# Feed-forward's first norm moved within the last slots of local attention

### What is the reference?

```python
h = shift_token(x)                       # second half of the features comes from the token before
q, k, v = split(h @ wqkv, 3)
q, k = rotary_xpos(l2norm(q) * qs, l2norm(k) * ksc)
x = x + local_attention(q, k, v) @ wo    # windows of 64, each looks at itself and the one before
h = shift_token(x)
mu = h.mean(-1, keepdims=True)
var = h.var(-1, keepdims=True)
h = (h - mu) / sqrt(var + 1e-05) * lg + lb
h = h @ w1 + b1
a, g = split(h, 2)
x = x + (a * gelu(g)) @ w2 + b2
```

### What does the change do?

The upper half of the norm on ScalarE moves from the end of slot `NT + 1` to the end of slot `NT + 2`. The statistics on VectorE move from the end of slot `NT` into slot `NT + 1`, behind the last tile's maximum. The power on GpSimd, the shift and the lower half on VectorE keep their places.

```diff
@@ scalar (ACT)
-                    if n == NT + 1:
+                    if n == NT + 2:
                         qf["ln"].apply_act(act, L * NB, lambda t: [HB[:, t, HALF:D]], lambda t: [SHB[0][:, t, :]])\
                           .then_inc(qf["hb"].sem, 1)
@@ vector (DVE)
                         dve.tensor_reduce(mx[:, :], SCH, AX, ALU.max, negate=True).then_inc(q["nmx"].sem, 1)
+                    if n == NT + 1:
+                        dve.wait_ge(qf["shd"][0].sem, L * NB * 16 + 32)
+                        qf["ln"].stats(dve, L * NB, lambda t: [S[:, t, 0:HALF], SHB[0][:, t, :]])
                     if has(n, 1):
@@ vector (DVE), end of the slot
-                    if n == NT:
-                        dve.wait_ge(qf["shd"][0].sem, L * NB * 16 + 32)
-                        qf["ln"].stats(dve, L * NB, lambda t: [S[:, t, 0:HALF], SHB[0][:, t, :]])
                     if n == NT + 1:
                         qf["ln"].shift(dve, L * NB)
                         qf["ln"].apply(dve, L * NB, lambda t: [HB[:, t, 0:HALF]], lambda t: [S[:, t, 0:HALF]])\
```

### What does the profiler show before the change?

One profiled execution on the slowest core, in us unless ns is written; L12 is line 12 of the kernel. 1 busy time (PEld: TensorE's weight loads), 2 busy tenths in 40 slices (PEclk: granted clock), 3 DMA queues, 4 the chain that ended last, 5 costly groups with the idle time before them and its releaser, 6 DMA issues. The chain is left out here.

```text
span 2542.8 us, 61218 instructions
## 1 busy us (share of the span) xinstructions
PE 2355.8 (93%) x21440; PEld 1513.3 (60%) x21440; DVE 2077.4 (82%) x6003; ACT 1735.4 (68%) x4218; POOL 1397.1 (55%) x1516
## 2 busy tenths in 40 slices
PE   5599999999898999999999976999999999699997
PEld 2277777777565777777775643555555554455553
DVE  7688888888566888888886878888888885499997
ACT  6777877877445877877875675466666667366665
POOL 6777777776224777777763542233333334256655
PEclk8799999999899999999999988799999999799999
DMA  4011111111001111111110026122222220000000
GB/s 129 23 31 36 33 34 36 32 35 40 11 17 44 35 32 36 36 31 36 34 37 14 17 73 183 49 69 73 70 70 73 67 72 21 1 14 13 13 13 17
DMA packets 81189, 108.14 MB, mean 43 GB/s; under 512 B 31962, under 2 KB 57462, under 8 KB 76150
## 3 DMA queue, kind: packets, MB, share of 16 engines
q1 hardware_dynamic: 79846, 103.70, 15.6%
q10 hardware_dynamic: 1040, 0.52, 0.1%
HBM read 48.27 MB, written 16.78 MB: 26 GB/s over the span
## 5 line engine op out<-in xcount | busy, mean ns | idle before, releaser
L1522 DVE TENSOR_REDUCE maxima<-scores_a 128x1 f32<-128x512 f32 (+3 forms) x1024 | 429.9, 481 | 77.3 <-PE scores_a L1420 77.2
L1402 POOL TENSOR_SCALAR_AFFINE_SELECT probs_t<-probs_t 128x384 f32<-128x384 f32 (+1 forms) x512 | 196.5, 408 | 372.7 <-ACT probs_t L1504 372.7
L623 POOL TENSOR_TENSOR rnorm<-sumsq,mhalf 128x16 f32<-128x16 f32 x128 | 372.7, 2912 | 45.8 <-DVE sumsq L868 44.6
L1502 ACT ACTIVATE probs_t<-scores_b 128x1024 f32<-128x1024 f32 x256 | 262.2, 1024 | 169.1 <-PE scores_b L1468 169.1
L619 POOL TENSOR_TENSOR rot_a<-rot_a,rot_b 128x512 f32<-128x512 f32 x128 | 163.5, 1278 | 239.8 <-DVE rot_b L858 239.8
L1418 PE MATMUL scores_a<-k_stack,q_stack 72*128 72x512 bf16 (+3 forms) x1024 | 243.6, 314 | 9.3 <-PEq L1134 8.6
L615 POOL TENSOR_TENSOR rot_a<-rot_a,rot_b 128x512 f32<-128x512 f32 x128 | 216.3, 1690 | 0.0
L776 ACT ACTIVATE o_t<-o_ps 128x512 f32<-128x512 f32 x128 | 76.4, 597 | 189.6 <-PE o_ps L690 189.6
L1420 PE MATMUL scores_a<-mk 128*128 128x128 bf16 x1024 | 196.8, 227 | 0.0
L1468 PE MATMUL scores_b<-q_stack,k_stack 75*128 75x512 bf16 (+3 forms) x1024 | 186.4, 305 | 4.7 <-ACT probs_t L1502 4.4
L1433 PE MATMUL o_t_quad<-probs_t,values_quad 128*32 128x512 f32 (+3 forms) x2048 | 178.1, 443 | 2.6 <-POOL probs_t L1402 2.6
(11 more groups left out here) (214 smaller groups left out, 6660.8 us busy)
## 6 DMA issues: line engine op xcount, KB each, us to landing
vx<-v SPq DMA_DIRECT2D x256, 130.0 KB, 2.3
q_stack<-qk_split SPq DMA_DIRECT2D x96, 192.0 KB
k_stack<-qk_split SPq DMA_DIRECT2D x96, 192.0 KB
qk_split<-qk_parts SPq DMA_DIRECT2D x16, 768.0 KB, 4.1
out_dram<-out SPq DMA_DIRECT2D x16, 256.0 KB, 2.3
s_shifted<-S SPq DMA_DIRECT2D x32, 127.0 KB
wq<-in_L_ffn_wqkv SPq DMA_DIRECT2D x2, 768.0 KB, 5.5
q_stack<-neg_max_parts SPq DMA_DIRECT2D x96, 8.0 KB, 1.8
```

Source lines behind the costliest of these rows:

```text
L623: pool.tensor_tensor(rn[:, :], ss[:, :], mhalf[:, :], ALU.pow).then_inc(q["rn"].sem, 1)
L1402: pool.affine_select(diag, diag, [[0, n_], [1, P]], ALU.is_ge, 0.0, base=0, channel_multiplier=-1).then_inc(cut.sem, 1)
L1502: act.activation(PT[u][c][:, 0:1024], B[:, 0:1024], ACT.Exp).then_inc(ex.sem, 1)
L1522: last = dve.tensor_reduce(MX[g][:, hh % GH, i:i + 1], A[:, OFF[i]:OFF[i] + (i + 1) * P], AX, ALU.max)
```

### How long did it take before?

| | before |
|---|---|
| time, median of 3 runs | 2541.47 us (2536.43 to 2542.23) |
| time of the profiled execution | 2544.48 us |
| its span | 2542.8 us |
| PE busy | 2355.8 us (93%) |
| VectorE (DVE) busy | 2077.4 us (82%) |
| ScalarE (ACT) busy | 1735.4 us (68%) |
| GpSimd (POOL) busy | 1397.1 us (55%) |

### What was expected?

The prediction took the longest chain of waits in the last slots of local attention as the bound. Its terms summed to about 2.0 us a layer, 4 us for both (0.16%), giving 2537.5 us, range 2533 to 2542.

### Did it help?

Run time stayed within half a per cent, down by 0.47%.

The kernel with the change takes 2526.1 us (median of 10 runs, 2522.96 to 2535.73), the kernel before 2539.2 us (median of 10, 2536.39 to 2542.23). The ratio is 0.9953 with a 95% interval of 0.9941 to 0.9965: 0.47% faster, about 12 us; the two medians differ by 13.1 us. The forecast was 2537.5 us, 2533 to 2542.

A forecast was written before the change was run, and what follows sets the result against it.

The forecast's parts named there:

- A chain of waits bounds the drain, and not a busy engine: Last slots of local attention, both layers: one tile passes alone, so the longest chain of waits bounds the time.
- The last four exponentials no longer stand behind the norm, and 1.4 to 1.5 us a layer come back: Last tile on ScalarE: exponentials move 5.4 us earlier, TensorE's 1.44 us wait goes; at most 1.4 to 1.5 us return.
- The statistics moved behind the maximum give 0.4 to 0.9 us a layer: Last tile on VectorE: the first four exponentials no longer wait 0.42 us for the maximum; gain 0.4 to 0.9 us.
- The moved norm costs nothing: ScalarE, end of drain: the norm's 1.43 us fall where it waits for the last weighted sum, done before feed-forward.
- The clock is 0.51 in the middle of the drain, and other pauses can shift where it is low, by 2 or 3 us either way: TensorE, layer 0: clock 0.51 mid-drain, 0.70 in feed-forward's first slots; other pauses may shift it, 2 or 3 us either way.
- The one way to be slower was a clock that stays low longer into feed-forward: Feed-forward's opening, both layers: loss from a longer low clock exceeds the gain; about 2546 us, chance 0.02 for slower.

### Why was the prediction wrong?

The prediction had the direction and the gain from the order right and missed the size by a factor of three: about 4 us were forecast, about 12 were measured. (Of the 11.4 us between the forecast time and the measured one, another 2.3 are the starting point: the median before was 2541.47 us in three runs and 2539.2 in ten.) The main cause of the measured outcome is that TensorE keeps its full clock through the drain, the last slots of attention, and into the opening of feed-forward. With the old order left as it was and three of TensorE's pauses in each drain merely filled with unneeded transposes, the kernel was already 0.36% faster (interval 0.2 to 0.52%). By that about 9 of the 12 us are clock and the rest is order. The split is rough, as the intervals are wide (5 to 13 us for the fillers, 9 to 15 for the change), but the profiled stretches point the same way: at least 8.4 of their 13.5 us are clock.

- **A chain of waits bounds the drain, and not a busy engine.** Right. All engines do the same work before and after, and the drain went from 25.62 to 20.05 us (layer 0) and from 25.23 to 20.05 (layer 1). But TensorE's own instructions are links of that chain, and their length goes with its clock.
- **The last four exponentials no longer stand behind the norm, and 1.4 to 1.5 us a layer come back.** Close. At full clock, moving the upper half alone took layer 0's drain from 22.23 us (old order, pauses filled) to 20.58, 1.65 us. The forecast took the wait of 1.44 us from a profile at half clock; at full clock the same wait measured 1.9 us.
- **The statistics moved behind the maximum give 0.4 to 0.9 us a layer.** Right for the order: with the upper half moved, moving the statistics as well took layer 0's drain from 20.58 to 20.05 us (0.53) and layer 1's from 20.94 to 20.05 (0.89). Beside the moved upper half they are worth more in the medians (a gain of 0.29% without them, 0.47% with them, some 4.5 us, with intervals that overlap a little), and filling the pause that they shorten, in their place, gave 0.49%. The statistics moved alone gave 0.03%, which can't be told from nothing.
- **The moved norm costs nothing.** Right: in layer 0 it ran at 640.97 us, straight behind the copies, and ScalarE still waited 1.80 us for the next transposes behind it.
- **The clock is 0.51 in the middle of the drain, and other pauses can shift where it is low, by 2 or 3 us either way.** This is the step that failed. It took the low clock as a given of the drain, priced its movement as noise around zero, and put nothing for it into the sum of 4 us. In fact the change shortens one pause of TensorE in layer 0 (1.39 to 0.85 us) and takes away another (1.44 us), the clock stayed at 1.00 in all four stretches of the profile after, and this was the largest term. In layer 0 the drain had a mean clock of 0.77 and the opening of feed-forward 0.69. With the old order and filled pauses both ran at 1.00 and were 3.4 us (25.62 to 22.23) and 2.8 us (14.12 to 11.35) shorter. Layer 1's drain, at 0.80 before, was 2.3 us shorter with filled pauses (25.23 to 22.97), though its clock still fell at the end. That is at least 8.4 of the 13.5 us by which the four stretches shrank, and leaves at most 5.1 for the order, near the 4 us of the forecast.
- **The one way to be slower was a clock that stays low longer into feed-forward.** It didn't come: the opening of feed-forward ran at 1.00 in both layers, where in the profile before it did so only in layer 1.

The numbers for this step stood in the profile before. The projection took 1.91 us in the middle of the drain and 1.16 elsewhere, the output's transposes 1.12 and 0.66. These are the short ones, earlier in the same drain:

```profile
635.16 0.66 PE L690 MATMUL o_ps<-ident,o_normed 128*128 128x128 f32 x4
636.56 1.16 PE L715 MATMUL qk_ps<-wo,o_t 128*128 128x128 f32 x8 [0.31 <-ACT o_t L776]
```

An estimate that goes through the old order's chain with the short durations, made before the kernel with filled pauses was run, gave 3.0 us for the drain of layer 0, 2.3 for that of layer 1 and 2.8 for the opening of feed-forward in layer 0, about 8 us before any wait is taken away. The filled kernel measured 3.4, 2.3 and 2.8. The page "TensorE: Matmul & The Clock Gate" of the Trainium skill, in Part 1, says that the throttled state is the default and that activity releases it. By that rule a change that thickens TensorE's work should lift the clock, and the trace agrees: the granted clock of layer 0's drain went from 0.77 to 1.00.

No single pause decides. In the profile before the clock was low behind a pause of 1.39 us. With the upper half moved alone, the same instructions with the same pause ran at full clock in one execution. With the statistics moved alone, or the first pause filled alone, the clock held there in layer 0 and fell up to 5 us behind a wait of 1.9 us. The times agree best where the upper half is moved and pauses are filled as well: with the first pause filled four runs were within 2525.15 to 2527.38 us, and with the whole change and its remaining pauses filled four were within 2522.07 to 2525.3, where ten runs of the upper half alone spread over 2527.12 to 2535.84. But filling both the first pause and the wait of 1.9 us in the old order was not enough: in layer 1 the clock fell at the end of the drain (the last projection took 1.56 us instead of 1.16), and the ten runs spread over 2528.99 to 2540.55. What exactly makes the clock fall is left open by these runs. Nor was it seen where the clock fell in executions that were timed without a profile; their mean granted clock fits (0.970 to 0.972 in the runs of the change up to 2526.6 us, 0.965 to 0.966 in its three above 2531).

### What carries over to other kernels?

When a stretch of the profile shows a granted clock below 1.00, price a change to its waits twice: once with the durations as they stand, and once with the chain at full-clock durations, including the stage behind it. A single profile is one draw of the clock. Two kernels whose profiled stretches agreed within 0.05 us, the upper half moved alone and the same with the first pause filled, had medians of 2532.93 us (ten runs) and 2526.14 (four). To find out how much of a gain is clock, fill TensorE's pauses with matmuls that nobody reads, leave the order alone, and see in the profile that the fillers delayed nothing and that the clock was kept.

### What did the runs show of the hardware?

- In the kernel before no pause of TensorE was longer than 1.44 us in the drain of layer 0 and 1.74 us in that of layer 1, with many short matmuls between the pauses. The granted clock still fell to 0.50 and stayed there from 639 to 649 us, again from 653 to 663 us across the boundary of the blocks, and in layer 1 from 1336 to 1344 us.
- Two kernels that give TensorE the same work up to a point ran at different levels behind it: the four transposes of the last tile took 0.98 us in the kernel before and 0.66 with the upper half alone moved, behind equal pauses of 1.39 us. One kernel also differs from run to run: with the upper half alone moved ten runs took 2527 to 2536 us, with mean granted clocks of 0.972 down to 0.965. The page "TensorE: Matmul & The Clock Gate" of the Trainium skill, in Part 1, says of the ramp at a kernel's start that it varies between runs of one kernel. This spread of the clock fits that, but no run here shows the ramp by itself.
- Work that nobody needs made the kernel faster: with the old order and 32 extra transposes in each of the two drains it took 9 us less. TensorE still waited 0.37 us for ScalarE's exponentials behind the last 14 of them, so they fitted into the pause and delayed nothing.
